# Fused attention and top-2 mixture of experts: two output banks, routing one step earlier, and a dispatch without memory sets

### Which function is being tuned?

```
xn  = layernorm(x)
k, q, v = xn @ Wk.T + bk, xn @ Wq.T + bq, xn @ Wv.T + bv      # 128 -> 128
att = softmax(causal(q @ k.T / sqrt(128))) @ v                # per batch, 1024 x 1024
probs = softmax(xn @ Wr + br)                                 # 16 experts
gate  = the two largest probs of each token, the rest 0
ffn = sum_e gate[e] * (relu(xn @ W1[e] + b1[e]) @ W2[e] + b2[e])   # 128 -> 512 -> 128
out = x + att + ffn
```

### Which lines change?

The list XG of load chunks gets finer at the start, and a second list PG takes its place for `pairs_of` and for GpSimd's waits. The attention outputs are spread over both banks by the list BANK, and TensorE's new `bank_free` waits, for a tile in bank 1, for the routing steps that read that bank. The routing steps move: rank 1 to before the loop, rank 2 a step later, rank 3, the tiles of experts and the tile table a step earlier. The memory set behind each scatter of the dispatch goes, with GpSimd's wait for it. `addresses(1)` and `addresses(2)` move to before the transpose of the first expert tile. Two products, not four, stand behind each of the transposes of expert tiles 0 and 1 (SECOND = 6). For the last expert tile `result(44)` comes before `hidden(46)`.

```diff
-    XG = [0, 2, 4, 8, 12, 24, 36, TILES]
+    XG = [0, 1, 2, 3, 4, 8, 12, 24, 36, TILES]
+
+    PG = [0, 4, 8, 12, 24, 36, TILES]
...
-    FIRST = 4
+
+    BANK = [0, 1, 0, 1, 0, 1, 0, 1, 0, 1, 0, 0, 1, 0, 1, 0]
+    RANKS2, RANKS3, ROWS, SUMS = 2, 4, 6, 10
+    FIRST, SECOND = 4, 6
...
                                             rows_i[:, t, :], None).then_inc(rows_sent, 16)
-                    step(pool.memset(tick[:, 0, 0:256], 0.0))
...
-                if j in XG:
-                    pool.wait_ge(pair_done, XG.index(j) + 1)
+                if j in PG:
+                    pool.wait_ge(pair_done, PG.index(j) + 1)
...
             row_max(2)
+            rank(1)
             choose(2)
...
-                if t == 7:
+                if t == ROWS:
                     first_rows()
                 if t + 3 < NT:
                     row_max(t + 3)
-                if t == 0:
-                    rank(1)
                 if t == 1:
+                    largest(3)
+                if t == RANKS2:
                     rank(2)
-                if t == 2:
-                    largest(3)
-                if t == 4:
+                if t == RANKS2 + 1:
                     choose(3)
-                if t == 5:
+                if t == RANKS3:
                     rank(3)
                     tiles_of_experts()
-                if t == 6:
+                if t == RANKS3 + 1:
                     experts_of_tiles()
-                if t == 7:
+                if t == ROWS:
                     rows_of_tiles()
...
-            pairs_of(0)
...
-                if j + 1 in XG[1:-1]:
-                    pairs_of(XG.index(j + 1))
+                if j == 1:
+                    pairs_of(0)
+                if j + 1 in PG[1:-1]:
+                    pairs_of(PG.index(j + 1))
...
-                if t >= 1:
-                    pe.wait_ge(o_read, t)
+                bank_free(t)
+                weigh(t, 0, i + 1).then_inc(o_done, 1)
+
+            def bank_free(t):
+
+                same = [u for u in range(t) if BANK[u] == BANK[t]]
+                if same:
+                    pe.wait_ge(o_read, same[-1] + 1)
                 else:
 
                     pe.wait_ge(v_copied, NG)
-                weigh(t, 0, i + 1).then_inc(o_done, 1)
+                if BANK[t]:
+                    if t > RANKS3:
+                        pe.wait_ge(slotrow_done, 4)
+                        pe.wait_ge(total_read, 1)
+                    else:
+                        pe.wait_ge(slotrow_done, 3 if t > RANKS2 else 2)
+                    if t > ROWS:
+                        pe.wait_ge(erow_done, 1)
+                        pe.wait_ge(words_done, 1)
+                    if t > SUMS:
+                        pe.wait_ge(scale_done, 1)
...
-                if t < 2:
-                    ranks(t + 1)
-                if t == 5:
+                if t in (RANKS2, RANKS3, ROWS, SUMS):
+                    pe.wait_ge(o_read, [u for u in range(t + 1) if BANK[u] == 1][-1] + 1)
+                if t == RANKS2:
+                    ranks(2)
+                if t == RANKS3:
                     ranks(3)
-                if t == 7:
+                if t == ROWS:
...
             scores(2)
+            ranks(1)
             project_qk(5)
...
-            pe.wait_ge(scale_done, 1)
+            bank_free(NT - 1)
             weigh(NT - 1, 0, FIRST)
+
+            addresses(1)
+            addresses(2)
             slot_transpose(0)
+            weigh(NT - 1, FIRST, SECOND)
             slot_transpose(1)
-            weigh(NT - 1, FIRST, TB).then_inc(o_done, 1)
+            weigh(NT - 1, SECOND, TB).then_inc(o_done, 1)
             for j in range(TILES):
+                if j == TILES - 1:
+
+                    result(j - 2)
                 hidden(j)
-                if j >= 2:
+                if 2 <= j < TILES - 1:
                     result(j - 2)
                 for i in range(j + AHEAD if j else 2, min(j + AHEAD + 1, TILES)):
                     slot_transpose(i)
-                addresses(j + 1)
+                if j >= 2:
+                    addresses(j + 1)
```

More of the change, by code:

```diff
@@ L832, in attended @@
                 dve.wait_ge(o_done, t + 1)
-                dve.scalar_tensor_tensor(out=xin[:, t, :], in0=pO[t == NT - 1][:, 0:D], scalar=rinv[:, t:t + 1],
+                dve.scalar_tensor_tensor(out=xin[:, t, :], in0=pO[BANK[t]][:, 0:D], scalar=rinv[:, t:t + 1],
                                          in1=xin[:, t, :], op0=ALU.mult, op1=ALU.add).then_inc(o_read, 1)
@@ L878, in pairs_of @@
             def pairs_of(n):
-                here = slice(XG[n], XG[n + 1])
-                dve.wait_ge(slots_in[n], 16 * (XG[n + 1] - XG[n]))
+                here = slice(PG[n], PG[n + 1])
+                for m, a in enumerate(XG[:-1]):
+                    if PG[n] <= a < PG[n + 1]:
+                        dve.wait_ge(slots_in[m], 16 * (XG[m + 1] - a))
                 step(dve.tensor_tensor(second[:, here], slots_i[:, here, D + 1], erow[:, here], ALU.not_equal))
@@ L1096, in attend @@
                     pe.wait_ge(pt_dve, sum(u % TB + 1 > G for u in range(t + 1)))
-                if t >= 1:
-                    pe.wait_ge(o_read, t)
+                bank_free(t)
[4 more added lines that the diff above has]
+                    pe.wait_ge(o_read, same[-1] + 1)
                 else:
                     pe.wait_ge(v_copied, NG)
-                weigh(t, 0, i + 1).then_inc(o_done, 1)
+                if BANK[t]:
[9 more added lines that the diff above has]
+                        pe.wait_ge(scale_done, 1)
             def weigh(t, a, z):
                 i = t % TB
-                bank = pO[t == NT - 1]
+                bank = pO[BANK[t]]
                 for j in range(a, z):
@@ L1115, in carry @@
                 bank = pO[1]
-                if t < 2:
-                    ranks(t + 1)
-                if t == 5:
+                if t in (RANKS2, RANKS3, ROWS, SUMS):
[3 more added lines that the diff above has]
+                if t == RANKS3:
                     ranks(3)
-                if t == 7:
+                if t == ROWS:
                     pe.wait_ge(total_read, 1)
                     tile_rows(bank)
-                if t == 10:
+                if t == SUMS:
                     pe.wait_ge(erow_done, 1)
```

### Where does the old version spend its time?

One profiled execution on the slowest core, in us unless ns is written; L12 is line 12 of the kernel. 1 busy time (PEld: TensorE's weight loads), 2 busy tenths in 40 slices (PEclk: granted clock), 3 DMA queues, 4 the chain that ended last, 5 costly groups with the idle time before them and its releaser, 6 DMA issues.

```text
span 163.1 us, 4994 instructions
## 1 busy us (share of the span) xinstructions
PE 147.1 (90%) x1384; PEld 130.8 (80%) x1384; DVE 110.3 (68%) x447; ACT 113.7 (70%) x335; POOL 117.2 (72%) x190
## 2 busy tenths in 40 slices
PE   5888989998599999778999999999999999999870
PEld 5755736667486768668999999999999999999760
DVE  1799767868785679468988977757645445443593
ACT  3486997998775667439999787788788775676200
POOL 7523877787887878001998998889989888887720
PEclk9999999999999999999999999999999999999996
DMA  4659999968112661265555442100010000100994
GB/s 137 172 182 409 406 407 409 383 105 294 50 49 69 173 153 39 57 135 103 128 123 148 109 102 82 40 1 29 32 54 16 35 31 20 43 30 34 305 341 127
DMA packets 24649, 22.69 MB, mean 139 GB/s; under 512 B 5649, under 2 KB 18331, under 8 KB 24496
## 3 DMA queue, kind: packets, MB, share of 16 engines
q1 hardware_dynamic: 22096, 18.14, 36.9%
q0 software_dynamic: 2528, 4.24, 7.5%
HBM read 16.02 MB, written 7.32 MB: 143 GB/s over the span
## 4 chain that ended last, share of the span: by engine, by line
PE 56%; POOL 25%; issue 7%; DVE 5%; DMA 3%; ACT 0%; SPq 0%; POOLq 0%
PE pOO L1200 27%; POOL slots_dram L471 18%; PE pS L1187 7%; PE pS L1189 6%; PE pS L1188 6%; POOL tick L473 6%; PE pT L1155 3%; PE pS L976 3%; DVE xin L950 2%; DMA slots_dram<-rows,slotrow 2%; DVE xin L946 2%; DMA slots<-slots_dram 1%; PE pS L1027 1%; DVE xin L958 1%; PE pOO L999 1%
## 5 line engine op out<-in xcount | busy, mean ns | idle before, releaser
L610 ACT ACTIVATE xT<-pS,b1t 128x128 f32<-128x128 f32 x188 | 53.9, 376 | 20.0 <-PE pS L1189 20.0
L479 POOL DMA_INDIRECT pairs_dram<-ybuf,pair x47 | 47.7, 1015 | 21.7 <-DVE ybuf L902 12.0
L1200 PE MATMUL pOO<-w,xT 128*128 x376 | 51.7, 281 | 0.0
L1200 PEld LDWEIGHTS pOO<-w,xT 128*128 128x128 f32 x376 | 45.5, 192 | 0.0
L471 POOL DMA_INDIRECT slots_dram<-rows,slotrow x32 | 31.4, 980 | 13.8 <-POOL tick L473 8.9
L1187 PE MATMUL pS<-xT,w1hi 128*128 128x128 f16 x188 | 33.9, 219 | 0.9 <-DVE w L808 0.8
L902 DVE SCALAR_TENSOR_TENSOR ybuf<-pOO,unscale,b2t 128x128 f32<-128x128 f32 x47 | 16.5, 350 | 26.8 <-PE pOO L1200 26.8
L1188 PE MATMUL pS<-xT,w1hi 128*128 128x128 f16 x188 | 33.9, 219 | 0.0
L1189 PE MATMUL pS<-xT,w 128*128 128x128 f16 x188 | 33.9, 219 | 0.0
L1109 PEld LDWEIGHTS pOO<-v,probsT 128*128 128x128 f32 x144 | 17.8, 191 | 8.4 <-issue 4.8
L486 POOL MEMSET tick<- 128x480 f32 x42 | 22.4, 533 | 0.0
(11 more groups left out here) (150 smaller groups left out, 219.2 us busy)
## 6 DMA issues: line engine op xcount, KB each, us to landing
w<-in_L_ffn_W SPq DMA_DIRECT2D x8, 1024.0 KB, 14.8
slots<-slots_dram SPq DMA_DIRECT2D x47, 65.0 KB, 2.0
w<-pairs_dram SPq DMA_DIRECT2D x8, 256.0 KB, 4.0
slots_dram<-slots SPq DMA_DIRECT2D x16, 65.0 KB
xin<-in_L_attn_x SPq DMA_DIRECT2D x4, 256.0 KB, 3.1
b2t<-in_L_ffn_b SPq DMA_DIRECT2D x1, 1024.0 KB, 7.6
out<-xin SPq DMA_DIRECT2D x8, 128.0 KB, 1.9
pairs_dram<-ybuf,pair POOLq DMA_INDIRECT x47
```

The lines of the kernel that those rows point to most:

```text
L479: pool.indirect_dma_start(pairs_dram, bass.IndirectOffsetOnAxis(ap=pair[:, j:j + 1], axis=0), ybuf[:, j % NYB, :], None, bounds_check=NT * ...
L610: ins = nc.scalar.activation(hid[:, j % NHB, here], pA(j)[:, here], ACT.Relu, bias=bias_of[c])
L1200: ins = pe.matmul(pO[r % 2][:, 0:D], hid[:, r % NHB, c * P:(c + 1) * P], second_weights(r, c), start=(c == 0), stop=(c == NCH - 1))
```

### How fast was the old version?

| | |
|---|---|
| median of three runs | 165.02 us |
| the profiled execution | 164.81 us |
| its span (first to last instruction) | 163.1 us |
| TensorE matmul busy | 147.1 us (90%) |
| TensorE weight load busy | 130.8 us (80%) |
| GpSimd busy | 117.2 us (72%) |
| ScalarE busy | 113.7 us (70%) |
| VectorE busy | 110.3 us (68%) |
| granted TensorE clock over the span | 0.992 |
| moved by DMA | 22.69 MB |

### What was predicted before the run?

GpSimd's scatter chain was taken as the bound, with TensorE's attention nearly as long beside it. First transpose 2.5 us earlier, plus 1.2, minus 0.45, saves 3.25 us: 165.02 to 161.8 us, range 159.9 to 164.2.

### Faster or slower?

The edit saved 2.7% of the run time.

The changed kernel takes 161.00 us in the median of six runs (160.67 to 161.19), the kernel before 165.37 us beside it (164.83 to 165.81): a ratio of 0.9731, 95% interval 0.9709 to 0.9753, 4.4 us faster. Measured again later, in other rounds, it was 160.91 us, ratio 0.9727 (0.9689 to 0.9765). The forecast was 161.8 us. The profiled execution took 160.75 us with a span of 159.0, against 164.81 and 163.1: 4.1 us less in both.

The account below looks back on a forecast made before the run.

Parts of the forecast that it names:

- The dispatch: GpSimd's scatters without memory sets: period 1.57 to 1.29 us, first load landed at 62.9, under the attention; TensorE's wait was 1.7.
- the finer chunks: Load waits at the start of the expert tiles: cost nothing, being waits for loads that landed before.
- I see no contention to gain or lose: GpSimd beside VectorE: scatters beside the attention took 0.96 to 1.21 us, so removing memory sets changes nothing there.
- Two banks and routing: Attention stage: fewer waits for VectorE's `attended`, some new ones; attention ends 1.4 us earlier, 3.2 at most, -1 at least.
- Addresses: Before the first expert transpose: 1.9 us of sequencer work, 1.4 covered by queued products, gap 0.5 us (0 to 0.85).
- the faster start: First expert tiles, from first transpose to `result(0)`: 3.6 us instead of 4.8, 1.2 us saved.
- The last tile: Last expert tile: TensorE waits for the relu before `result(46)`, cost 0.45 us (0.3 to 0.6).
- the pace: Rival, dispatch: scatter period stays 1.57 us without memory sets, only 0.75 us is left, 164.3 us; chance 0.09.
- nothing stalled: Denies the slower rival, dispatch: unpaced scatters stall; 175.5 us at a 1.95 us period, 167.7 at 1.7; chance 0.09.
- the bank waits: Rival, attention: new bank 1 waits and the copy cost as much as the old wait, 163.2 us; chance 0.10.
- more: Rival, attention and addresses: bank waits hide and the queue hides the addresses, 159.8 us; chance 0.12.

Follow-up runs that it names:

- The dispatch alone: Kernel before with only the dispatch's memory sets and their waits left out: 162.79 us, ratio 0.9869.
- the early reading: Changed kernel with the old last-tile order and TensorE's reading of expert numbers moved from behind the attention's loop to behind its step 10: 160.29 us, ratio 0.9699.

### Why was the prediction right, step by step?

**The dispatch** went nearly as forecast: period 1.27 (1.29 taken), last scatter 53.9 (54.6), its chain and that of the blank blocks under the attention, first load out at 59.8 (59.7 for the blanks done). The last is partly luck: `erow` was there 0.6 us earlier than forecast, and the blank blocks took 0.5 us longer. One reading was wrong: what I called SyncE's first load, at 67.39, is the second. TensorE waited for it only because the old first chunk is two tiles, and the first tile had landed 1.1 us earlier, at 68.7. So the finer chunks would be worth something where the loads are late; where they are early, as here, they are worth nothing, as I wrote. What I left out is that the memory sets themselves slowed VectorE. I wrote "I see no contention to gain or lose" because I looked at the scatters' durations only; VectorE's 0.35 us instructions stood in the same trace. The dispatch alone gave 2.2 us, not 1.7. Of the 2.05 us in its trace, 1.8 are the wait for the load (counted from the block's start, with the 2.53 us from there to a transpose that waits for nothing) and 0.2 the earlier attention.

**Two banks and routing.** Attention's end 1.5 us earlier (1.4 forecast), with the new waits where they were forecast: 0.43 for rank 3 (`attend(5)` at 39.20, forecast 39.3), 0.39 for the copy (0.8), 0.48 for `spread` (0.6). `attend(6)` at 42.49 (43.0), `attend(7)` at 46.03 (46.5). That 1.5 is so near to 1.4 is luck in part. I had worked it out from rows with memory sets; with these put back, the copy's wait is 0.8 as forecast, and the last block starts at 64.49, only 1.0 us earlier than before. The other 0.5 comes from VectorE without memory sets. Not seen was the 0.45 us at 63.94, where the reading of the expert numbers came to light once nothing else stopped TensorE; without it the term would have been larger. The credit is also shared differently than I put it: with one bank, or with the routing later, most of the gain stayed.

**Addresses.** I charged a gap of 0.5 us ahead of the first transpose (0 to 0.85). The profile shows none; counted from the block's start, the addresses cost 0.2. This is the mis-sized term. How much shows depends on what stood before: 0.3 with one bank and 0.15 with the early reading, as idle time of TensorE, and counted from the block's start 0.5 and 0.2. The other size, 1.2 us for the faster start, was 1.0: `hidden(0)` and `hidden(1)` came 1.14 and 2.04 us behind the first transpose (1.17 and 2.06 forecast), `hidden(2)` at 3.13 and not at 2.95. The Trainium skill's queue of 64 entries (TensorE: Matmul & The Clock Gate, "Architectural detail") had led to an estimate of 0.3 for the gap and was nearer than my 1.4 us of queued work.

**The last tile** cost 0.56 between `result(0)` and the last `y_of` (0.45 forecast), with 0.29 us of idle TensorE in its row, and about 0.3 us of the whole time, since the loads of the results can take its place.

**The sum.** Forecast 2.5 + 1.2 - 0.45 = 3.25; measured in the profiled pair 3.18 + 1.00 - 0.56 + 0.48 = 4.10. Of the 0.85 missing, 0.5 is the gap that the profile doesn't show (0.3 of it because the addresses cost less, 0.2 because of how the block's end is modelled), 0.1 the attention, 0.1 my rounding up of the first transpose, 0.5 the end of the last store, which varies, less 0.2 for the start and 0.1 for the tail. Against the rivals: the pace did not stay, nothing stalled (31 gaps of 0.30 us between the 32 scatters), and the bank waits did not cost what the old ones did. The result lies between the forecast and the rival "more".

### What carries over to other kernels?

Two chains that end at the same point hide each other: price each by how far the other one lies below it. Here neither part alone gave more than about half of what both gave, and once the later chain is short there is a point up to which it may be made longer for next to nothing (half of the memory sets came back within the spread). A wait that the profile names by an engine long done can be the engine's own sequencer, reading registers or working out addresses, as it was in both cases here; moved under queued products, this work cost about 0.2 us where it had cost 0.4 to 1.0. When you look for such a cost, measure from start to start, since a gap can hide in a modelled end. And filler work on GpSimd wasn't free beside a busy VectorE: look at the short instructions of the neighbour, not at the filler's own.

### What did the runs show of the hardware?

- Indirect DMAs issued one behind the other by GpSimd came every 1.26 us (0.96 and a gap of 0.30 or 0.31) for 32 in a row, also from 15 to 30 us, where the core's DMAs moved 407 to 409 GB/s in all.
- In kernels where GpSimd has a memory set of 128 x 256 (0.34 us) behind every scatter, five to seven of nine TENSOR_SCALAR instructions of VectorE (128 x 16, all but one from SBUF to SBUF) took 0.23 to 0.43 us instead of 0.17; without memory sets none or one did. TENSOR_TENSOR of the same size took 0.17 under a memory set, and `attended`, which reads PSUM too, 0.35 us with and without.
- The last of the 32 scatters took 2.78, 3.71 and 4.19 us from its start to its landing in three traces of kernels with memory sets.
- After 2.2 us without work TensorE's granted clock went to 0.50 (1.2 GHz) for some 3 us in one execution; after the 1.7 us of waiting in the kernel before it stayed at 1.00.
- Sequencer work of TensorE, the addresses of two tiles (about 0.85 and 1.06 us), cost 0.2 us behind the 22 products of the attention's last block, and 1.0 us where it stood behind the first expert tiles' products. The two lengths are estimates from the gaps in the earlier trace rows.
